# A flag for each batch, an earlier clear of the slot table, expert tiles one step later, and one exponential for both near banks

### What does this kernel compute?

```python
xn = _layernorm(x)
# attention
scores = einsum('bihd,bjhd->bhij', q, k) / sqrt(8)
rel = clip(i - j + 128, 0, 256)
scores = scores + transpose(rel_bias[rel], (2, 0, 1))[None]
attn = softmax(scores) @ v ; attn = attn @ W_out + b_out
# experts
topv, topi = top_k(xn @ Wg.T, 2); w = softmax(topv)
h = silu(xn @ W1[e].T + b1[e]) * (xn @ W2[e].T + b2[e])
moe = sum over the two experts of w * (h @ W3[e].T + b3[e])
out = x + attn + moe
```

### Which lines change?

- The bound on the scores and the flag are computed for each batch. The first uses only the first batch's queries and keys. The second batch's bounds are taken in steps 3 and 5, its flag in step 11, and the engines branch on it before step 32. The slower branch exists once for each batch.
- Three of four clears of the slot table are issued at the start of the kernel, the fourth behind the third store of query and key parts. The loads of the later bias tables are spread over the steps.
- The first query load is issued ahead of the second store; the first key loads move to ScalarE's queue. The values of the first batch are projected and saved earlier.
- Tiles run in steps 18 to 58 instead of 17 to 57. Step 17 becomes wide and step 60 stops being so.
- A near step that is wide takes one exponential over both banks, after both bias additions.
- GpSimd's additions of the expert rows come after the last step instead of after step 60.

The slower branch (load_general and the like) is left out of the diff.

```diff
-TILE_STEPS = [s for s in range(17, 58) if s not in (37, 45)]
+TILE_STEPS = [s for s in range(18, 59) if s not in (37, 45)]
...
+BOUND_STEPS = {3: [(2, 0)], 5: [(2, 1), (3, 0), (3, 1)]}
+FLAG_STEP = GROUPS + PAIRS - 1
...
-WIDE_STEPS = [7, 8, 9, 10, 12, 13, 14, 15, 16, 60, 61, 62, 63]
+WIDE_STEPS = [7, 8, 9, 10, 12, 13, 14, 15, 16, 17, 61, 62, 63]
...
-        SUM_BANK, WARM_BANKS, LOGIT_BANKS = 4, (3, 7), (7, 5)
-        RANK_BANK, V_BANKS = 5, (5, 6)
+        SUM_BANKS, SUM_COL, WARM_BANKS, LOGIT_BANKS = (2, 6), (0, 2 * P), (3, 4), (7, 5)
+        RANK_BANK, V_BANKS = 5, (2, 3, 5, 6)
...
+            def clear_slots(r):
+
+                sp.dma_start(xslot_dram.rearrange("(a r p) d -> r p a d", r=RING, p=P)[r],
+                             free_rows[:, r:r + 1, :].broadcast_to([P, X_SLOTS // RING, XCOLS])).then_inc(slots_clear, 16)
+
+            sp.wait_ge(zeros_ready, 1)
+            for r in range(RING - 1):
+                clear_slots(r)
...
             store_parts(0)
             sp.wait_ge(far_ready, 2 * PARTS)
             sp.dma_start(far_dram, far).then_inc(far_stored, 16)
-            store_parts(1)
-
             sp.wait_ge(parts_stored[0], 32)
             sp.wait_ge(shift_stored, 16)
             load_q(0, 0)
-            sp.wait_ge(far_stored, 16)
-            load_k(0, 0)
+            store_parts(1)
+            store_parts(2)
+            clear_slots(RING - 1)
             sp.wait_ge(parts_stored[1], 32)
-            load_k(0, 1)
+            load_k(sp, 0, 1)
             load_q(0, 1)
-            store_parts(2)
             store_parts(3)
 
 
             sp.wait_ge(flag_ready, 1)
             fast = sp.value_load(fast_i[0:1, 0:1], min_val=0, max_val=1)
             with sp.If(fast < 1):
...
             sp.wait_ge(b3_ready, 4)
             sp.dma_start(b3_dram.rearrange("a e f -> e a f"), b3_p[:]).then_inc(b3_stored, 16)
-            sp.wait_ge(zeros_ready, 1)
-            for r in range(RING):
-                sp.dma_start(xslot_dram.rearrange("(a r p) d -> r p a d", r=RING, p=P)[r],
-                             free_rows[:, r:r + 1, :].broadcast_to([P, X_SLOTS // RING, XCOLS])).then_inc(slots_clear, 16)
-            for hg in range(1, NHG):
-                load_toep(hg * HG, (hg + 1) * HG, ld_toep_rest)
-            sp.wait_ge(b3_stored, 16)
-            sp.wait_ge(b3_clear, 1)
-            sp.dma_start(b3_rows[0:PARTS * EXPERTS, :], b3_dram.rearrange("a e f -> (a e) f")).then_inc(ld_b3, 16)
+            load_toep(HG, 2 * HG, ld_toep_rest[1])
...
+                if s == NHG * GROUPS:
+
+                    with sp.If(fast_late < 1):
+                        load_general(1)
                 step(s // GROUPS, s % GROUPS)
+                if s == PAIRS + 2:
+                    load_toep(2 * HG, 3 * HG, ld_toep_rest[2])
+                if s == GROUPS:
+                    load_toep(3 * HG, 4 * HG, ld_toep_rest[3])
+                    sp.wait_ge(b3_stored, 16)
+                    sp.wait_ge(b3_clear, 1)
+                    sp.dma_start(b3_rows[0:PARTS * EXPERTS, :], b3_dram.rearrange("a e f -> (a e) f")).then_inc(ld_b3, 16)
+                if s == FLAG_STEP + 2:
+
+                    sp.wait_ge(flag_ready, BATCH)
+                    fast_late = sp.value_load(fast_i[0:1, 1:2], min_val=0, max_val=1)
...
+            pool.iota(xn_row[:].bitcast(I32)[:, :, D], pattern=[[P, TILES]], base=0, channel_multiplier=1).then_inc(ids_ready, 1)
+            link(pool.memset(free_rows[:], 0.0))
+            pool.iota(free_rows[:].bitcast(I32)[:, :, D], pattern=[[P, RING]], base=TOPK * TOK, channel_multiplier=1).then_inc(zeros_ready, 1)
             pool.wait_ge(xn_ready, BLOCKS)
             pool.memset(okc[:, 6:7], 0.0).then_inc(pool_chain, 1)
             pool.memset(v_aug[:], 0.0).then_inc(pool_chain, 1)
             chain[0] += 2
             pool.wait_ge(pool_chain, chain[0])
-            pool.memset(v_heads[:, :, :, DK:DK + 1], 1.0).then_inc(pool_chain, 1)
-            chain[0] += 1
+            pool.memset(v_heads[:, :, :, DK:DK + 1], 1.0).then_inc(v_clear, 1)
...
+            split_rest(0)
+            pool.wait_ge(b3_ready, 1)
+            pool.tensor_tensor(b3_r[:], b123_sb[:, GV:BIASES], b3_p[:, 0, :], ALU.subtract).then_inc(b3_ready, 1)
+            split_rest(1)
             pool.wait_ge(ld_bv, 16)
             for n in range(HALVES):
                 add_value_bias(n)
+            split_rest(2)
+            split_rest(3)
...
+                if s == NHG * GROUPS:
+
+                    with pool.If(fast_late < 1):
+                        total_general(1)
                 step(s // GROUPS, s % GROUPS)
-                if s == TILE_STEPS[-1] + DRAIN + 1:
-
-                    for n in Y_ORDER:
-                        pool.wait_ge(xb_ready, n + 1)
-                        add_tiles(n)
+                if s == FLAG_STEP + 2:
+
+                    pool.wait_ge(flag_ready, BATCH)
+                    fast_late = pool.value_load(fast_i[0:1, 1:2], min_val=0, max_val=1)
+            pool.wait_ge(xb_ready, NCH)
+            for n in Y_ORDER:
+                add_tiles(n)
 
...
+            def save_v(n):
+
+                act.wait_ge(v_ready, n + 1)
+                act.activation(v_heads[:, CT * n:CT * (n + 1), :, 0:DK], ps[:, V_BANKS[n], :].rearrange("p (t h d) -> p t h d", h=HEADS, d=DK),
+                               ACT.Copy).then_inc(v_saved, 1)
+
             act.wait_ge(ld_consts, 16)
             act.wait_ge(ld_bqk, 16)
-            for n in (0, 2):
-                save_xt(n)
-                save_xt(n + 1)
-                if n == 0:
-                    root(1)
+            save_xt(0)
+            save_xt(1)
+            root(1)
+            save_qk(0)
+            save_mid(0)
+            save_qk(1)
+            act.wait_ge(v_clear, 1)
+            for n in range(HALVES):
+                save_v(n)
+            act.wait_ge(ld_b123, 16)
+            act.activation(b3_p[:, 0, :], b123_sb[:, GV:BIASES], ACT.Copy).then_inc(b3_ready, 1)
+            act.wait_ge(rstd_ready, BATCH)
+            act.activation(std0[:], rstd[:], ACT.Exp).then_inc(std_ready, 1)
+            act.activation(before[:], before_f, ACT.Copy).then_inc(before_ready, 1)
+            save_mid(1)
+            save_xt(2)
+            save_xt(3)
+            act.wait_ge(b3_ready, 2)
+            act.activation(b3_p[:, 1, :], b3_r[:], ACT.Copy).then_inc(b3_ready, 1)
+            act.wait_ge(parts_stored[0], 32)
+            act.wait_ge(far_stored, 16)
+            act.wait_ge(ring_clear, 1)
+            load_k(act, 0, 0)
+            for n in (2, 3):
                 save_qk(n)
                 save_mid(n)
-                save_qk(n + 1)
-                save_mid(n + 1)
-
-            def save_v(n, bank):
-
-                act.wait_ge(v_ready, n + 1)
-                act.activation(v_heads[:, CT * n:CT * (n + 1), :, 0:DK], ps[:, bank, :].rearrange("p (t h d) -> p t h d", h=HEADS, d=DK),
-                               ACT.Copy).then_inc(v_saved, 1)
-
-            for n in range(HALVES):
-                save_v(n, n)
-
-            act.activation(before[:], before_f, ACT.Copy).then_inc(before_ready, 1)
-            act.wait_ge(ld_b123, 16)
-            act.activation(b3_p[:, 0, :], b123_sb[:, GV:BIASES], ACT.Copy).then_inc(b3_ready, 1)
-            act.wait_ge(b3_ready, 2)
-            act.activation(b3_p[:, 1, :], b3_r[:], ACT.Copy).then_inc(b3_ready, 1)
-
-            act.activation(std0[:], rstd[:], ACT.Exp).then_inc(std_ready, 1)
-
-            act.wait_ge(split_q, NCH)
-            act.wait_ge(split_k, NCH)
+
             act.wait_ge(const_stored, 16)
             act.wait_ge(far_stored, 16)
             act.wait_ge(ext_stored, 32)
                     p = probs[:, (g % 2) * HG + h, :]
                     bank = score_bank(it, g, h)
                     if h == 2 and it == 0 and g in (V_GROUP + 1, V_GROUP + 2):
-                        save_v(HALVES + g - V_GROUP - 1, V_BANKS[g - V_GROUP - 1])
-                    if g in NEAR_GROUPS:
+                        save_v(HALVES + g - V_GROUP - 1)
+                    if it * GROUPS + g in WIDE_STEPS:
+
+                        if g in NEAR_GROUPS:
+                            act.wait_ge(near_added, it * NEAR_BANKS + near_before(g, h + 1, 0))
+                        act.wait_ge(scores_ready, n + 2)
+                        act.activation(p, ps[:, bank:bank + 2, :].rearrange("p b t -> p (b t)"), ACT.Exp,
+                                       scale=QSCALE).then_inc(probs_ready, 2)
...
-            def bound(n):
-
-                for s in range(2):
-                    last = dve.tensor_reduce(absmax[:, s, n:n + 1], part[:, s, 0, n * CHUNK:(n + 1) * CHUNK], AX, ALU.max, apply_absolute_value=True)
-                return last
+            def bound(n, side):
+
+                dve.wait_ge(qk_saved, 2 * n + side + 1)
+                return dve.tensor_reduce(absmax[:, side, n:n + 1], part[:, side, 0, n * CHUNK:(n + 1) * CHUNK], AX, ALU.max, apply_absolute_value=True)
+
```

(166 more changed lines are left out.)

142 lines of the change are left out of this document (73 added, 69 removed).

### What did one profiled run look like?

One profiled execution on the slowest core, in us unless ns is written; L12 is line 12 of the kernel. 1 busy time (PEld: TensorE's weight loads), 2 busy tenths in 40 slices (PEclk: granted clock), 3 DMA queues, 4 the chain that ended last, 5 costly groups with the idle time before them and its releaser, 6 DMA issues.

```text
span 344.7 us, 13842 instructions
## 1 busy us (share of the span) xinstructions
PE 321.6 (93%) x5579; PEld 168.2 (49%) x5579; DVE 235.8 (68%) x655; ACT 296.6 (86%) x530; POOL 205.2 (60%) x271
## 2 busy tenths in 40 slices
PE   5888899989997999999999999999999999999965
PEld 5557424333332456555555655455555555553323
DVE  7998777686186627993499637993499628991663
ACT  1868798999997989999999988999989989999950
POOL 8446810777773366667666764567645767663740
PEclk9999999999999999999999999999999999999999
DMA  6494899841274555655454734555244626311722
GB/s 173 71 287 121 257 179 226 256 136 49 84 187 98 129 146 153 163 150 141 138 128 137 176 112 125 136 162 132 91 141 105 185 86 155 119 39 52 210 63 61
DMA packets 71596, 47.89 MB, mean 139 GB/s; under 512 B 31238, under 2 KB 65350, under 8 KB 71515
## 3 DMA queue, kind: packets, MB, share of 16 engines
q1 hardware_dynamic: 68347, 41.65, 47.5%
q0 software_dynamic: 2272, 4.69, 4.0%
q10 hardware_dynamic: 912, 0.66, 1.1%
HBM read 35.19 MB, written 11.98 MB: 137 GB/s over the span
## 4 chain that ended last, share of the span: by engine, by line
PE 54%; POOL 12%; DVE 9%; DMA 9%; SPq 6%; issue 5%; ACT 4%; POOLq 0%; ACTq 0%
PE ps L1476 19%; PE ps L1377 19%; PE ps L1410 9%; POOL xslot_dram L681 9%; PE ps L1423 5%; DMA xslot_dram<-free_rows 4%; ACT probs L843 3%; DVE ps L1016 2%; SPq L434 2%; DVE xn_row L904 2%; DMA xslot_dram<-xn_row,slot 2%; DMA xn_cols<-y_dram 1%; SPq L488 1%; POOL x_sb L696 1%; SPq L413 1%
## 5 line engine op out<-in xcount | busy, mean ns | idle before, releaser
L843 ACT ACTIVATE probs<-ps 128x512 f32<-128x512 f32 x384 | 201.1, 617 | 20.8 <-DVE ps L1016 16.0
L1476 PE MATMUL ps<-q_aug,k_aug 128*32 128x512 bf16 x2048 | 153.3, 380 | 4.1 <-ACT probs L843 1.4
L1377 PE MATMUL ps<-probs,v_aug 128*32 128x512 f32 x1024 | 132.4, 593 | 5.0 <-ACT probs L843 4.9
L1476 PEld LDWEIGHTS ps<-q_aug,k_aug 128*32 128x32 bf16 x2048 | 52.5, 96 | 107.3 <-ACT probs L843 60.2
L1016 DVE SCALAR_TENSOR_TENSOR ps<-ps,ndelta,toep 128x256 f32<-128x256 f32 (+2 forms) x160 | 74.2, 513 | 34.2 <-PE ps L1476 32.8
L1016 DVE SCALAR_TENSOR_TENSOR ps<-ps,toep 128x384 f32<-128x384 f32 (+2 forms) x160 | 64.0, 449 | 19.2 <-PE ps L1476 18.5
L847 ACT ACTIVATE probs<-ps 128x1024 f32<-128x1024 f32 x64 | 62.9, 1031 | 6.1 <-PE ps L1476 6.1
L713 POOL TENSOR_TENSOR gated<-gv_sb 128x256 f32<-128x256 f32 x39 | 28.4, 728 | 54.6 <-DVE gv_sb L1152 54.0
L687 POOL DMA_INDIRECT y_dram<-ytok,meta x39 | 39.2, 1005 | 13.8 <-DVE ytok L1163 8.3
L681 POOL DMA_INDIRECT xslot_dram<-xn_row,slot x32 | 31.2, 975 | 26.0 <-DMA xslot_dram<-free_rows 16.0
L1377 PEld LDWEIGHTS ps<-probs,v_aug 128*32 128x32 f32 x1024 | 30.2, 110 | 31.4 <-ACT probs L843 10.0
(11 more groups left out here) (143 smaller groups left out, 220.3 us busy)
## 6 DMA issues: line engine op xcount, KB each, us to landing
w_ring<-in_w_t SPq DMA_DIRECT2D x39, 256.0 KB
w_ring<-in_w_t SPq DMA_DIRECT2D x39, 128.0 KB, 3.4
q_aug<-parts_dram SPq DMA_DIRECT2D x144, 32.0 KB
k_aug<-parts_dram SPq DMA_DIRECT2D x48, 96.0 KB
toep<-ext_dram SPq DMA_DIRECT2D x4, 768.0 KB, 4.1
parts_dram<-room SPq DMA_DIRECT2D x8, 384.0 KB, 3.7
xslot_dram<-free_rows SPq DMA_DIRECT2D x4, 650.0 KB, 13.0
room<-xslot_dram SPq DMA_DIRECT2D x36, 64.0 KB
```

What stands on the lines that cost most here:

```text
L843: act.activation(p[:, j2 * CHUNK:(j2 + 1) * CHUNK], ps[:, bank + j2, :], ACT.Exp, scale=QSCALE).then_inc(probs_ready, 1)
L1377: last = mm(ps[32 * h:32 * h + VROW, PV_BANKS[c], :], v_aug[:, b * BLOCKS + j, at:at + VROW], probs[:, (g % 2) * HG + h, j2 * CHUNK:(j2 + ...
L1476: last = mm(ps[strip:strip + 32, score_bank(it, g, h) + j2, :], k_aug[:, h, j * P + strip:j * P + strip + 32], q_aug[:, h, c * CHUNK:(c + ...
```

### What were the times without the change?

| what | value |
|---|---|
| time, median of 3 runs | 344.78 us (344.24 to 344.88) |
| profiled execution | 346.46 us, span 344.7 us, granted clock 1.0 |
| busy: TensorE / VectorE / ScalarE / GpSimd | 321.6 / 235.8 / 296.6 / 205.2 us |
| exponentials of one bank (L843) | 384, 201.1 us busy |
| exponentials of two banks (L847) | 64, 62.9 us busy |
| scatters of tokens (L681) | 32, 31.2 us busy |

### Faster or slower?

Change in run time: +2.4%.

The changed kernel takes 353.7 us (median of 4 runs, 353.19 to 353.82), the kernel before 344.83 us: a ratio of 1.0235 (95% interval 1.017 to 1.030), so it is slower by 9 us. Its profiled execution has a span of 352.0 us at a mean granted clock of 0.981, against 344.7 us at 1.0; the profiled execution of the kernel before took 346.46 us, 1.6 us more than its median, so the spans differ by 7.3 us only.

The account below looks back on a forecast made before the run. It took the first scores' wait for the flag to bound the opening, then ScalarE up to the first expert tile. Gains of 3, 4.5, 1, 3 and 1 less 1.5 gave 11 us: 334.0 us, range 328.5 to 339.5.

Parts of the forecast that it names:

- five gains and one loss: The whole sum: 3 + 4.5 + 1 + 3 + 1 - 1.5 = 11 us, so 334 us.
- The opening: Ahead of the first exponential at 36.70 us: earlier flag and query loads, keys off SyncE's queue; 3 us gained.
- worst case: Clears delay parts stores, first exponential 5 us late, additions end after the last projection: 347 us; chance of slower 0.04.
- One exponential for both banks: Near wide steps: ScalarE falls from 4.9 to 4.1 us, half a microsecond left per step; 4.5 us over nine steps.
- the tail's 1 us: Tail: three wide steps there gain 1 us more.
- The wait at the first tile: ScalarE's 2.34 us wait goes, since scatters start near 52 us instead of 59.91; 1 us net gained.
- The tail: GpSimd's additions follow every step, so VectorE's 3.3 us wait goes with what waits behind it; about 3 us gained.
- The second flag: A register load and a branch added on a saturated TensorE; about 1.5 us lost.

### Why the forecast of 334 us was wrong

The main cause of the slowdown is the early clear of the slot table. With the clears put back late and all else of the change kept, the kernel took 344.88 us instead of 353.7, and the first exponential came at 35.89 us instead of 44.97. The forecast had summed five gains and one loss, 11 us in all; its step on the opening had the wrong sign, and so had the one on the exponentials. The clears explain why the change is slower, but not the whole distance to 334 us: with them late it still gained nothing, mainly because the joined exponentials cost 3 us where 5.5 us of gain were forecast.

- **The opening, forecast 3 us gained, measured 8.3 us lost.** The opening is the stretch up to the first exponential. The forecast named the risk, clears sharing the DMA engines with the first stores and ScalarE waiting for these in order, but it gave it no term of its own in the sum and 5 us in its worst case (347 us). The trace of the kernel before held the price: there four clears of the slot table, 650 KB each, took from 40.9 us to 59.6 us to be issued and land, some 19 us, and the issues of the third and fourth took 2.8 and 3.7 us. Put at 10.85 us, the last of three lands at 27.9 us, and the first query and key parts, stored from 17.58 to 22.08 us in the kernel before, fall into that time. The clears delayed them in two ways: SyncE, which issues in order, needed 3.81 us for the next load instead of 0.39 and 2.49 us for the one behind it instead of 0.50, so the first of the two stores was issued at 23.07 us instead of 17.58; and the second then needed 8.1 us from issue to landing instead of 3.4, so that both had landed at 31.83 us instead of 22.08. Each way makes about half of the delay. The three early clears alone, put into the kernel before, delay the first exponential from 36.70 to 40.62 us.
- **What made the 4 us into 8.** The change also moved the first key loads to ScalarE's queue, ahead of copies on which VectorE, GpSimd and the flag depend. ScalarE computed nothing for 9.27 us, most of it a wait for the stores, and the flag was set at 39.05 us instead of 34.00. With the key loads back on SyncE's queue and the clears still early, the first exponential came at 39.93 us and the time was 350.14 us. TensorE, idle for 10.70 us, was granted 0.5 (1.2 GHz) of its clock from 31.6 to 45.3 us, and the router's matmuls, the warm-up matmuls and the first scores took 6.25 us in sum instead of 3.40 at the full 2.4 GHz. How much of that reaches the time is not shown: a run with 34 more matmuls in the long wait moved the fall of the clock and gained nothing (353.76 us).
- **Without the clears the opening is worth 0.8 us and not 3.** The flag does come sooner, at 30.17 us instead of 34.00, but two small VectorE operations ahead of it took 0.98 and 1.07 us instead of 0.15 each, TensorE waited 2.04 us for the second of them, and the clock then fell to 0.5 from 30.0 to 36.8 us. With 7 more matmuls in that wait and the near exponentials split, the first exponential came at 33.73 us, which is the forecast 3 us; but the clock fell later instead, step 0 took 6.19 us instead of 4.67, and at the start of step 1 1.4 us were left. What was left out of the sum besides is that the work taken out of the opening has to be done later. In the changed kernel steps 0 to 6 take 2.05 us more: 1.03 in step 1, where VectorE now searches the first batch's expert indices, and 0.20 in step 5 with three of the second batch's bound reductions. Another 0.52 is in step 0, into which the lower clock reaches, and 0.40 in step 6, which goes when the exponentials are split.
- **One exponential for both banks, forecast 5.5 us gained with the tail's 1 us, measured 3.0 us lost.** The forecast took the mean durations on the page of the profile, 0.617 us for one bank and 1.031 for two, as what each costs the engine. They overlap. In the kernel before, ScalarE ran nine exponentials of one bank in 4.55 us, 0.505 us each. Two of them cost 1.01 us and a joined one 0.94, which saves 0.3 us a step at most (from start to start it is 0.48 us for one and 0.92 for a joined one, and the saving is 0.16 us a step). The joined one must wait for both bias additions, which shows as gaps of 0.20 to 0.32 us. Splitting them again made the kernel 3.1 us faster (350.56 us). The profile of the kernel before had the answer, since its near steps 13 to 16 took 3.83 to 4.11 us where the forecast said 4.9. The Trainium skill, Perfetto Trace Analysis, section DVE / Act Engine Instruction, says that the reported time of such an instruction reaches to the acknowledgement of its writes, while the next may begin to read when the last has left the arithmetic; by that, a mean duration overstates the distance, and the trace agrees (0.48 us from start to start, against a mean duration of 0.617).
- **The wait at the first tile, forecast 1 us net, measured 2.65 us gained** over steps 17 to 23. The wait did go, but not for the reason given, and that the sign came out right is in part luck. The forecast had GpSimd's scatters of the tokens start near 52 us instead of 59.91, because the table is cleared sooner; they started at 66.93 us, since the whole opening was late and the first scatter now waited for VectorE's weights of the tokens. Counted from the first exponential that is only 1.3 us sooner. Nor does it need an early clear: with the clears late the scatters start at 60.1 us, no sooner than before, and step 17 still takes 4.47 us instead of 7.07. The first tile runs in step 18 instead of 17, and by this trace one step more of room does it.
- **The tail, forecast about 3 us, right in mechanism by the trace, and given back in part.** Step 62 fell from 8.13 to 4.64 us, because the normalisation no longer stands behind the eight additions on GpSimd; from step 61 to the end 3.12 us are gained. Steps 58 to 60, where the tiles now end and step 60 is not wide any more, take 1.27 us more; 0.46 of it is the wait of a joined exponential and goes when they are split. No run changed the additions alone.
- **The second flag, forecast 1.5 us lost, cost about 0.6 us**, in step 11 (4.83 us instead of 4.21). The branch ahead of step 32 left no mark: 5.00 us in both kernels.

With the clears late, the near exponentials split and seven matmuls in the short wait, the change took 340.57 us, 1.8% under the kernel before (0.8 to 2.8%). What stays open is how the 8.8 us split exactly between the clears, ScalarE's wait and the clock: the parts act on each other, and the run that kept TensorE busy over the long wait only moved the fall of the clock.

### What carries over to other kernels?

Before a big transfer is moved early, ask what small transfer on the critical path it will stand in front of, on the issuing engine's queue as well as on the DMA engines, and take its length from the trace (issue to landing, all pieces), not its share of bandwidth. A DMA issue that waits for a landing belongs on an engine with nothing urgent behind it. And price an instruction in a gapless run by the distance between starts (the run's length over its count comes close, and is a little more), not by its mean duration.

### What did the hardware show that was not expected?

- A DMA issue is not always 0.4 us: behind two clears of 650 KB the third took 4.64 us to issue, the next load 3.81 and one of 8 KB 2.49, on the same queue.
- TensorE's clock fell to 0.5 also after short idle stretches in an opening that was busy otherwise: with the clears late TensorE waited 2.04 us up to 29.64 us, and the granted clock fell at 30.0 us; in the kernel before, whose waits there were 0.9 us and less, it stayed at 1.0. The length of one wait does not decide it, though. With three early clears put into the kernel before, the clock was at 0.5 from 25.25 to 28.66 us, and no wait of TensorE between 10.3 us and then was longer than 0.63 us; with the clears late and 7 matmuls in the 2.04 us wait it fell at 32.9 us, where the last wait had been 0.48 us.
- Two VectorE operations on 16x1 elements took 0.98 and 1.08 us while GpSimd ran its subtractions, and 0.15 us each in the kernel before. VectorE and GpSimd in the changed kernel:

```profile
36.19 0.14 DVE L1022 TENSOR_TENSOR okc<-ps,okc 16x1 f32<-16x1 f32 x1
36.37 0.98 DVE L1023 TENSOR_TENSOR okc<-okc 16x1 f32<-16x1 f32 x1
37.39 1.08 DVE L1024 TENSOR_TENSOR okc<-okc 16x1 f32<-16x1 f32 x1
...
36.19 2.27 POOL L647 TENSOR_TENSOR room<-toep,room 128x512 bf16<-128x512 f32 x2 [8.79 <-ACT room L819]
```

The first, which reads PSUM and one SBUF operand, is not slowed; the two with two SBUF operands are. The Trainium skill, SBUF — State Buffer, section SBUF: two separate sides, says that VectorE with two SBUF inputs and a GpSimd operation that reads SBUF take a shared pair of ports in turn, each for its whole instruction; by that, each of the two small operations waits for one subtraction of about 1.1 us, and the trace agrees.
